# A perceiver layer on one core: the opening reordered, context fetched by pairs of groups, and the keys of thirteen groups turned by DMA transposes

### What does this kernel compute?

```python
# context 4096 x 192, latents 256 x 256, 4 heads of 64
xn = layernorm(ctx, ln_x_g, ln_x_b)
ln = layernorm(latents, ln_l_g, ln_l_b)
q  = ln @ Wq.T
kv = concatenate([xn @ Wkv.T, ln @ Wlkv.T], axis=1)     # 4352 rows
k, v = kv[..., :256], kv[..., 256:]
qn, kn = rmsnorm(q, qn_g) * SCALE, rmsnorm(k, kn_g)     # per head
attn = softmax(where(mask, qn @ kn.T, -max))
x = x + (attn @ v) @ Wo.T + bo
x = x + delta(layernorm(x));  x = x + mlp(layernorm(x))
x = x + experts(layernorm(x))                           # top 1 of 8
```

### What does the change do?

It does the following.

- Thirteen groups' `k16` go to `keyB` by two DMA transposes each (128 x 512 f16) on the sync queue, and not through TensorE, PSUM and ScalarE; the last four groups stay as they were. `copy_high` follows on the same queue. ScalarE's `high` waits for the transposes of two groups back.
- Context comes by two groups at a time into two slots of double size; from the third pair on ScalarE's queue issues the loads.
- The loop over groups 7 to 14 is unrolled, so all waits are on constants.
- In the opening the weights come in two halves on two queues, the weights' mean is taken off ahead of the latents' norm, 42 matmuls on constant ones are put in front on TensorE, the queries are worked on one to two groups later, and the two large memsets of GpSimd are dropped (the scores read 66 rows of `keyA` in place of 128).
- The first maxima start two groups later, the first four two at a time. The value half of the bias product is made at the end. The later stages' tables are loaded after the context, on the sync queue.

```diff
+        def maxima_at(g):
+            return {8: (0, 1), 9: (2, 3)}.get(g, (g - 6,) if g > 9 else ())
...
+        def load_duo(engine, j):
+            at, to = j * 2 * PAIR, (j + 1) * 2 * PAIR
+            engine.dma_start(ctxn[j % 2], v(ctx[0, at:to], "(g t p) c -> p g t c", g=2, t=2)
+                             ).then_inc(sem(f"ctx_in{j % 2}"), 16)
+            engine.dma_start(ctxt[j % 2], v(ctxT[:, at:to], "(k p) n -> p k n", k=2)
+                             ).then_inc(sem(f"ctx_in{j % 2}"), 16)
...
+            def turn_keys(g, s):
+
+                sp.wait_ge(sem("lo_done"), g + 1)
+                for t in range(2):
+                    sp.dma_start_transpose(keyB[:, :, g * PAIR + t * P:g * PAIR + (t + 1) * P],
+                                           v(k16[:, s, t], "p h d -> p (h d)")).then_inc(sem(f"keyB_in{s}"), 16)
 
             def copy_high(g):
 
-                sp.wait_ge(sem("keyB_done"), 16 * (g + 1))
+                sp.wait_ge(sem(f"keyB_in{g % 2}"), 32 * (g // 2 + 1))
                 sp.wait_ge(sem("keyA_in"), 16 * (g + 1))
                 sp.dma_start(keyA[0:DH, :, bass.ds(g * PAIR, PAIR)], keyB[0:DH, :, bass.ds(g * PAIR, PAIR)]
                              ).then_inc(sem("keyA_in"), 16)
...
-            with sp.Fori(2, NCP // 2 - 1) as it:
-                for s in range(2):
-                    reload(2 * it + s, s)
-                    copy_high(2 * it + s - 4)
...
+            for g in range(NPAIR - LATE + 3):
+                if 2 <= g < NPAIR - LATE + 2:
+                    turn_keys(g - 2, g % 2)
+                if g >= 3:
+                    copy_high(g - 3)
...
@@ gpsimd
-            pool.memset(qT_max, 0.0)
-            pool.memset(qT_exp, 0.0)
-            pool.memset(per_head_room[:, :, 0:NKEY // 2], 0.0).then_inc(sem("rows_clear"), 1)
...
-            with pool.Fori(0, 4) as it:
-                for k in range(2):
-                    pool_step(2 * it + 7 + k, (7 + k) % 2)
...
@@ scalar, high and act_step
-                if not isinstance(g, int) or g >= 2:
-                    act.wait_ge(sem("key_tr"), g - 1)
+                if g >= NPAIR - LATE + 2:
+                    act.wait_ge(sem("key_tr"), g - 1 - (NPAIR - LATE))
+                elif g >= 2:
+                    act.wait_ge(sem(f"keyB_in{s}"), 16 * (g - s))
...
                 if has(g, NCP):
                     values(g, s)
+                if g % 2 and g // 2 + 2 < NCP // 2:
+                    act.wait_ge(sem("ctx_stats"), g + 1)
+                    load_duo(act, g // 2 + 2)
...
-                if has(g - 4, NPAIR):
-                    store_keys(g - 4, s)
...
@@ vector
-                if has(g - 6, NPAIR):
-                    group_max(g - 6, g - 6, 6, s)
+                for i in maxima_at(g):
+                    group_max(i, i, 6, i % 2)
+
+            less_mean()
+            latents()
...
@@ tensor
+            for _ in range(WARM):
+                pe.matmul(bank[5][:, 0:P], ones16[:], ones16[:], start=True, stop=True)
...
-                if has(g - 3, NPAIR):
-                    turn_keys(g - 3, 1 - s)
-                if has(g - 6, NPAIR):
-                    first_scores(g - 6, s)
+                for i in maxima_at(g):
+                    first_scores(i, i % 2)
```

More of the change, by code:

```diff
@@ L54 @@
 LATE = 4
+WARM = 42
 LAG = 3
@@ L66 @@
 NLEV = 7
+TABLES = 16 * 5
 C_ID = 0
@@ L164, in perceiver_layer @@
         take, pos = region(S)
-        ctxn = v(take(2 * 2 * DC), "p (s t c) -> p s t c", s=2, t=2)
-        ctxt = v(take(2 * 2 * PAIR, parts=CT), "p (s k n) -> p s k n", s=2, k=2)
+        ctxn = [v(take(2 * 2 * DC), "p (g t c) -> p g t c", g=2, t=2)]
+        ctxt = [v(take(2 * 2 * PAIR, parts=CT), "p (k n) -> p k n", k=2)]
         wc = two(take(2 * 512, parts=CT))
@@ L205, in perceiver_layer @@
         bfree = two(take(2 * P, parts=CT))
+        ctxn += [v(take(2 * 2 * DC), "p (g t c) -> p g t c", g=2, t=2)]
+        ctxt += [v(take(2 * 2 * PAIR, parts=CT), "p (k n) -> p k n", k=2)]
         take, pos = region(S)
@@ L303, in perceiver_layer, with wait_ctx, load_ctx @@
         block = stack.enter_context(nc.Block())
-        cn = v(ctx[0], "(g t p) c -> g p t c", t=2, p=P)
-        cT = v(ctxT, "(k p) (g n) -> g p k n", k=2, g=NCP)
+        def load_duo(engine, j):
[4 more added lines that the diff above has]
+                             ).then_inc(sem(f"ctx_in{j % 2}"), 16)
+        def wait_ctx(engine, g):
+            if g == 0:
+                engine.wait_ge(sem("ctx_first"), 32)
+            else:
+                engine.wait_ge(sem(f"ctx_in{g // 2 % 2}"), 32 * (g // 4 + 1))
         @block.sync
         def _(sp):
[L311 to L321, removed]
+            def load_ctx(g, name):
+                sp.dma_start(ctxn[0][:, g], v(ctx[0, g * PAIR:(g + 1) * PAIR], "(t p) c -> p t c", t=2)
+                             ).then_inc(sem(name), 16)
+                sp.dma_start(ctxt[0][:, :, g * PAIR:(g + 1) * PAIR], v(ctxT[:, g * PAIR:(g + 1) * PAIR], "(k p) n -> p k n", k=2)
+                             ).then_inc(sem(name), 16)
+            def turn_keys(g, s):
[3 more added lines that the diff above has]
+                                           v(k16[:, s, t], "p h d -> p (h d)")).then_inc(sem(f"keyB_in{s}"), 16)
             def copy_high(g):
-                sp.wait_ge(sem("keyB_done"), 16 * (g + 1))
+                sp.wait_ge(sem(f"keyB_in{g % 2}"), 32 * (g // 2 + 1))
                 sp.wait_ge(sem("keyA_in"), 16 * (g + 1))
@@ L328, in copy_high @@
                              ).then_inc(sem("keyA_in"), 16)
[L330 to L337, removed]
-            with sp.Fori(2, NCP // 2 - 1) as it:
-                for s in range(2):
-                    reload(2 * it + s, s)
-                    copy_high(2 * it + s - 4)
-            for g in range(NCP - 6, NPAIR - LATE):
-                copy_high(g)
+            sp.dma_start(colc, cols_ctx).then_inc(sem("colc_in"), 16)
+            sp.dma_start(wc_raw[:, 0], wkvT[0:CT]).then_inc(sem("wc_in0"), 16)
+            load_ctx(0, "ctx_first")
+            load_ctx(1, "ctx_in0")
+            sp.dma_start(wq, v(wqT, "(k p) n -> p k n", k=2)).then_inc(sem("wq_in"), 16)
+            load_duo(sp, 1)
+            for g in range(NPAIR - LATE + 3):
[3 more added lines that the diff above has]
+                    copy_high(g - 3)
+                if g == 0:
+                    sp.dma_start(keyA[DH:DH + 1], key_ones).then_inc(sem("keyA_in"), 16)
+                    sp.wait_ge(sem("mask16_done"), 1)
+                    for h in range(HEADS):
+                        sp.dma_start(keyA[DH + 1:KR, h, :], mask16).then_inc(sem("mrow_in"), 16)
+                if g == 2:
+                    sp.dma_start(wl, v(wlkvT, "(k p) n -> p k n", k=2)).then_inc(sem("latent_weights_in"), 16)
             sp.wait_ge(sem("ctx_stats"), NCP)
             sp.wait_ge(sem("kv_mm"), NPAIR)
+            sp.wait_ge(sem("bw_mm"), 2)
             sp.dma_start(gw, v(gates, "(k p) n -> p k n", p=P)).then_inc(sem("delta_weights_in"), 16)
@@ L352, in _ @@
             sp.dma_start(wo_at, v(woT, "(k p) n -> p k n", k=2)).then_inc(sem("delta_weights_in"), 16)
+            early = ROW["bo"][0]
+            sp.dma_start(rowv[:, early:], rows[early:].partition_broadcast(P)).then_inc(sem("tables_in"), 16)
+            sp.dma_start(cst[:, C_TRI:], consts[:, C_TRI:]).then_inc(sem("tables_in"), 16)
+            sp.dma_start(colv[:], cols).then_inc(sem("tables_in"), 16)
+            sp.dma_start(gt_sb[:], v(gateT, "(k p) n -> p k n", p=P)).then_inc(sem("tables_in"), 16)
+            sp.dma_start(lrw_sb[:], lrw).then_inc(sem("tables_in"), 16)
             for e in range(NRES):
@@ L379, in _ @@
         def _(pool):
+            pool.memset(ones16[:], 1.0).then_inc(sem("ones16_set"), 1)
             pool.memset(mhalf[:], -0.5)
@@ L382, in _ @@
             pool.memset(ones[:], 1.0)
-            pool.memset(ones16[:], 1.0)
             pool.memset(cmean, 1.0 / DC)
@@ L398, in _, with gain_queries, scale_queries @@
             power(R_LAT)
-            pool.memset(qT_max, 0.0)
-            pool.memset(qT_exp, 0.0)
-            pool.memset(per_head_room[:, :, 0:NKEY // 2], 0.0).then_inc(sem("rows_clear"), 1)
-            pool.wait_ge(sem("lat_done"), H2)
-            pool.wait_ge(sem("tables_in"), 80)
-            pool.tensor_tensor(gqk, row("qn_g"), row("kn_g"), ALU.mult).then_inc(sem("pool_link"), 1)
[L409 to L413, removed]
+            pool.wait_ge(sem("rows0_in"), 16)
+            pool.tensor_tensor(gqk, row("qn_g"), row("kn_g"), ALU.mult).then_inc(sem("pool_link"), 1)
+            def gain_queries():
+                pool.wait_ge(sem("q_sq"), 2)
+                pool.wait_ge(sem("pool_link"), 1)
+                pool.tensor_tensor(heads8(qf), heads8(qf), gqk.unsqueeze(1).to_broadcast([P, 2 * HEADS, DH]), ALU.mult
+                                   ).then_inc(sem("pool_link"), 1)
+            def scale_queries():
+                pool.wait_ge(sem("qr_ready"), 1)
```

(110 more changed lines are left out.)

64 lines of the change are left out of this document (32 added, 32 removed).

### What does the profiler show before the change?

How to read it: one execution, slowest core, us unless ns; L and a number is a source line. 1 busy time by engine, 2 the same in 40 slices (tenths; PEclk the granted TensorE clock), 3 DMA queues, 4 the chain that set the end, 5 groups by cost and what they waited for, 6 DMA issues and landing times.

```text
span 321.6 us, 6591 instructions
## 1 busy us (share of the span) xinstructions
PE 280.8 (87%) x2199; PEld 231.9 (72%) x2199; DVE 186.2 (58%) x509; ACT 161.3 (50%) x346; POOL 138.6 (43%) x172
## 2 busy tenths in 40 slices
PE   1988999999964998888979789888688999999995
PEld 0576878787752796777967666765465999999993
DVE  2549577777789799999967454763568000000001
ACT  1154588888887797897989702110113221111220
POOL 1955777877785475666557713500231000000000
PEclk9999799999997799999999979997999999999999
DMA  7923144433329601706217099500000043000000
GB/s 209 330 83 108 51 115 130 116 101 113 82 58 368 246 3 30 249 3 198 83 45 234 2 305 409 219 0 0 0 2 0 2 145 119 0 2 0 2 0 33
DMA packets 27745, 33.72 MB, mean 105 GB/s; under 512 B 2180, under 2 KB 24324, under 8 KB 27588
## 3 DMA queue, kind: packets, MB, share of 16 engines
q1 hardware_dynamic: 26112, 30.68, 29.5%
q10 hardware_dynamic: 1608, 2.71, 2.7%
HBM read 31.38 MB, written 0.26 MB: 98 GB/s over the span
## 4 chain that ended last, share of the span: by engine, by line
PE 44%; DVE 24%; issue 6%; POOL 6%; ACT 4%; DVEq 1%; POOLq 0%; ACTq 0%
PE bank L1180 26%; DVE S L843 4%; PE bank L1315 3%; PE bank L1327 3%; DVE S L948 3%; PE bank L1316 3%; PE bank L1264 2%; POOL S L424 2%; POOL S L419 2%; PE bank L1329 1%; PE bank L1529 1%; DVE small L832 1%; ACT S L631 1%; DVE S L960 1%; POOL R L430 1%
## 5 line engine op out<-in xcount | busy, mean ns | idle before, releaser
L1180 PE MATMUL bank<-S 96*128 96x256 f32 (+4 forms) x376 | 87.6, 387 | 5.1 <-DVE S L997 1.9
L1180 PEld LDWEIGHTS bank<-S 96*128 96x128 f32 (+2 forms) x376 | 68.5, 189 | 20.3 <-ACT S L514 4.5
L631 ACT ACTIVATE S<-bank 128x512 f16<-128x512 f32 (+1 forms) x136 | 68.5, 621 | 10.7 <-PE bank L1316 10.4
L462 POOL TENSOR_TENSOR S<-S 128x256 f16<-128x256 f32 x68 | 51.8, 762 | 29.2 <-ACT S L631 18.5
L843 DVE TENSOR_REDUCE S<-bank 128x2 f32<-128x512 f32 (+1 forms) x68 | 46.2, 683 | 1.5 <-PE bank L1264 1.0
L1147 DVE TENSOR_TENSOR S<-bank,S 128x256 f16<-128x256 f32 x9 | 3.8, 424 | 62.9 <-ACT S L687 37.5
L948 DVE TENSOR_TENSOR S<-S 128x256 f16<-128x256 f32 x68 | 32.1, 475 | 8.5 <-PE bank L1329 4.3
L1315 PE MATMUL bank<-S,R 128*128 128x256 f16 x136 | 34.6, 280 | 1.7 <-ACT S L631 1.1
L1316 PE MATMUL bank<-S,R 128*128 128x256 f16 x136 | 34.2, 278 | 0.0
L1327 PE MATMUL bank<-R,S 128*128 128x129 f16 x272 | 32.5, 221 | 1.2 <-POOL S L462 0.9
L1180 PE MATMUL bank<-R,S 128*128 128x256 f32 x144 | 32.6, 380 | 0.0
(11 more groups left out here) (187 smaller groups left out, 443.9 us busy)
## 6 DMA issues: line engine op xcount, KB each, us to landing
R<-in_wo_dram SPq DMA_DIRECT2D x9, 1024.0 KB, 8.3
R<-in_wi_dram SPq DMA_DIRECT2D x5, 1024.0 KB, 13.4
wi_res<-in_wi_dram SPq DMA_DIRECT2D x4, 1024.0 KB, 8.7
S<-in_ctx_dram SPq DMA_DIRECT2D x16, 192.0 KB, 2.8
S<-in_ctxT_dram SPq DMA_DIRECT2D x16, 192.0 KB, 2.8
R<-R SPq DMA_DIRECT2D x13, 128.0 KB
rowv<-in_rows_dram ACTq DMA_DIRECT2D x1, 1280.5 KB, 9.8
S<-in_gates_dram SPq DMA_DIRECT2D x1, 768.0 KB, 4.5
```

The source lines that it names most:

```text
L462: pool.tensor_tensor(p_lo[:, s, 0:T], prob[:, s, 0:T], p_hi[:, s, 0:T], ALU.subtract).then_inc(sem("plo0_done"), 1)
L631: ins = act.activation(dst[:, s], bank[s % 2], ACT.Exp, scale=1.0 / (RANGE * RANGE))
L1180: ins = pe.matmul(dst, lhsT[k], rhs[k], start=k == 0, stop=k == n - 1)
```

### What were the times without the change?

| what | us |
|---|---|
| time, median of 3 runs (lowest, highest) | 326.1 (323.85, 326.82) |
| span of the profiled execution | 321.6 |
| PE busy | 280.8 (87%) |
| DVE busy | 186.2 (58%) |
| ACT busy | 161.3 (50%) |
| POOL busy | 138.6 (43%) |

### What did the forecast say?

The prediction took TensorE, full in the context stage, as the limit: 326.1 us less 4.5 (ten groups) and 6 (opening) gives 315.6, about 316 us, with 305 to 335 holding it 8 times in 10.

### Faster or slower?

The edit cost 1.7% of the run time.

| | before | changed |
|---|---|---|
| time, median (lowest, highest) | 326.03 us (323.85, 326.82) | 330.56 us (329.02, 334.80) |
| span of the profiled execution | 321.6 us | 328.0 us |
| that execution's own time | not reported (estimate 323.4 us) | 329.81 us |
| ratio to before, 95% interval | | 1.0174 [1.0125, 1.0222] |

A forecast was written before the change was run, and what follows sets the result against it.

The forecast's parts named there:

- its slower alternative: Context stage: two transposes hold a group's k16 slot too long, 5.5 us a group, 336 us; slower by over 1%: 0.22.
- The gain expected of the transposes: Context stage, ten groups from 47 to 91 us: some 0.45 us less in each, 4.5 us in all.
- TensorE has no room: Context stage, 47 to 91 us: products 37.1, key transposes 6.1 and first maxima 3.8 us fill all 44 us.
- VectorE and GpSimd follow at 3.5 to 3.9 us a group: Context stage: VectorE and GpSimd come next after TensorE's about 4.1 us a group; constant waits shorten their gaps.
- ScalarE's 11 us: Context stage, 47 to 91 us: DMA transposes take 11.0 us of storing turned keys off ScalarE.
- The opening: First seven groups, 13 to 47 us at 4.9 us each: 28 us at the new pace, saving 6.
- priced at 1 us: Opening: queries that come later may cost 1 us, against about 1 saved by early mean and split weights.
- The later stages stay: Four last groups and the stages after the context: claimed unchanged, no term in the sum.

### Why was the prediction wrong?

The change moves the key transposes of thirteen groups from TensorE to DMA, moves the context loads to ScalarE's queue by pairs, reorders the opening, and lets the scores read 66 rows instead of 128. Forecast: 316 us. Measured: 330.56, against 326.03 before: the time moved the other way. It still lies between the 305 and 335 us named, but that is luck: neither the forecast's path nor its slower alternative led there.

**The main cause.** The gain expected of the transposes is absent, because TensorE did not set the pace of a group. Each group closes a loop of VectorE (scaled keys, statistics, sums), ScalarE (roots), VectorE (reciprocal) and GpSimd (scaling), in which every engine waits for the one before. That loop took 4.44 us a group before and 4.47 us after, while TensorE's busy time fell from 19.34 to 14.45 us of 20 (40 to 60 us). Putting the transposes back on TensorE, with the rest of the change kept, left the step at 4.47 us. Shortening VectorE's statistics in the kernel before, with all transposes on TensorE, cut the step to 4.14 us and the time to 317.7 us (ratio 0.977). So the change's own costs had only the earlier opening against them: single steps in which TensorE or ScalarE stood still, and the scores' 66 rows. With those steps removed (two more PSUM banks, and context loads cut from 768 to 56 KB a pair of groups) the ratio was 1.0006 where it was 1.0174, and the 66 rows alone cost 1.0% in the kernel before.

**"TensorE has no room" was the step that failed.** The forecast added up TensorE's instructions to 47 us in a stretch of 44 and took that for the limit. The sum was of overlapping instructions, and the chain of waits showed VectorE, ScalarE and GpSimd taking turns through that stage, with VectorE's keys waiting for GpSimd in nearly every step. The forecast had VectorE and GpSimd follow at 3.5 to 3.9 us a group; that leaves out what they wait for each other: in one step of 4.47 us of the changed kernel VectorE waited 1.28 us for GpSimd, and GpSimd 1.16 us for VectorE. TensorE was nearly as long as the loop, not longer: the loop could still be shortened by 0.3 us a group without TensorE being in the way. The 0.45 us a group forecast from the transposes measured as nothing (4.44 us before, 4.47 after).

**ScalarE's 11 us** of storing turned keys were freed as forecast (busy 11.67 us of 20 where it was 16.61) and were not on the loop either.

**The opening gave 2.75 us, not 6.** The sixth group's keys start at 41.39 us instead of 44.14. The forecast had let seven groups run at 4.0 us each. The five steps up to the sixth group took 26.8 us where they had taken 27.1, longer than the loop's 4.47 us each, so nearly all of the gain is the earlier first group (14.61 for 17.00 us). The longest of the five took 7.96 us: VectorE's work on the queries, which the forecast had priced at 1 us, stood in it until 41.35 us, and TensorE's products of that group, 2.18 us late for a context load, until 41.23 us. Which of the two weighed more was not tested.

**The context stage lost more than the opening gave.** From the sixth group to the sixteenth it takes 4.8 us longer. 2.9 us are one step in which TensorE, with four maxima taken two by two, waited 4.2 us for a PSUM bank and ran the next group at half clock; with two more banks that step fell from 7.39 to 4.48 us. 0.5 and 1.0 us are ScalarE waiting for transposes that lay beside a 768 KB context load. With those loads cut to 56 KB as well, every step was 4.46 to 4.53 us and the kernel 325.9 us, ratio 1.0006.

**The slower side named in the prediction** was that the transposes hold their slot of the split keys, if a pair takes over about 6 us to land or the queue over 4 us a group, and set a pace of 5.5 us, 336 us in all. The mechanism exists, but in single steps: pairs issued from 48.01 and 70.08 us let ScalarE go on only at 56.16 and 77.95 us, some 8 us later. The queue mostly spends 2.51 us issuing a group's two transposes and 0.60 us on its copy, under the 4.47 us of a step, and a transpose lands in 2.5 us (median) with the light context loads.

**"The later stages stay" failed too.** That the scores read 66 rows of keys and queries in place of 128, which came with dropping two memsets, cost 1.0% by itself (327.25 for 324.26 us, ratio 1.0103 [1.0076, 1.0130]) when put into the kernel before: TensorE returned to full clock later, and the first head took 22.5 us for 19.4. In the changed kernel that head takes 21.3 us. By its trace the attention starts 2.0 us later than before and the second head 4.0 us later. Of the 6.4 us between the two spans some 2.4 come behind that; stretches at a lower clock stand there (0.78 and 0.80 from 232 to 240 us, 0.59 from 248 to 252), though the kernel before has some too (0.74 and 0.84 from 216 to 224), and what brought them was not tested.

### What carries over to other kernels?

An engine that looks full is not yet the limit: follow the chain of waits around one period, and if it closes without that engine, work taken off it buys no shorter period; 0.4 us taken off one link of the loop, the statistics, did buy one here. Transfers put on a shared queue are priced beside what else moves at that moment, not by their median, and a slot that waits for them should not sit in the order of an engine of the loop. Before dropping zero rows from a matmul, look at the granted clock of the stretches where TensorE is coming back from idling.

### What did the runs show of the hardware?

- A matmul of 66 rows takes as long as one of 128: with 256 f16 columns 272 and 273 ns at full clock, and 418 and 421 ns at half clock, in the kernel before with the scores cut to 66 rows. The Trainium skill says the same of 32 rows (TensorE: Matmul & The Clock Gate, Why this matters for your kernels), and the trace agrees. What the rows change is the clock: with 66 rows in the products of the maxima and in half of those of the softmax TensorE stayed at 1.2 GHz (0.50) from 104 to 112 us, and at 0.55 from 112 to 116, though its matmuls followed each other without a wait from 106 us on; the 128-row kernel had a mean of 0.79 and then 1.00 in these stretches.
- A DMA transpose of 128 x 512 f16 occupies the sync queue for about 1.26 us (2.51 for two), against 0.60 us for a plain copy of 128 KB; from 40 to 90 us it lands in 2.5 us with the light context loads and 3.6 us with the full ones, medians. The Trainium skill calls these transposes as fast as regular DMAs (Advanced Engine Details and Errata, X-Bar Transpose (TRN2)); for the landing the traces agree (2.5 us for these 128 KB, where the kernel before has its 192 KB context loads land in 2.7 us); the issue took twice as long as the plain copy's.
- One DMA issue on ScalarE's queue mostly took 0.4 to 0.6 us, but 0.79 and 1.03 us once each in the changed kernel, and 1.98 us once with the keys turned by TensorE. ScalarE's own work waits meanwhile: behind the last its next instruction shows 1.55 us of idle time.
